# Turning an expert's sorted rows: 32x32 squares on VectorE in place of 128x128 transposes on TensorE

## The edit

SyncE loads a unit's rows by eight transfers in place of one, in pieces of 32 features (128 bytes): features `k*32` to `k*32+31` of each half `c` go to partitions `k*32` to `k*32+31`, the row modulo 32 giving the partition among them. One VectorE transpose of 32x32 squares then makes `xT_unit` in SBUF, features on partitions. ScalarE and VectorE split that in one instruction each. The turn has its place on VectorE behind step `TURN - 1` of the job before the unit. `xT_unit` lies over the router's tables. `s_unit_in` counts 16 for each transfer.

```diff
-                sp.dma_start(xt[u % 2][:, 0:n * D].rearrange("p (t d) -> p t d", d=D),
-                             sorted_dram[slot * P:(slot + n) * P, :].rearrange("(t p) d -> p t d", p=P)).then_inc(s_unit_in[u % 2], 16)
+                for k in range(P // SQ):
+                    rows_of = sorted_dram[slot * P:(slot + n) * P, :].rearrange("(s r) (c k f) -> k r c s f", r=SQ, c=DC, f=SQ)
+                    into = xt[u % 2][k * SQ:(k + 1) * SQ, 0:n * D].rearrange("r (c s f) -> r c s f", c=DC, f=SQ)
+                    for c in range(DC):
+                        sp.dma_start(into[:, c], rows_of[k, :, c]).then_inc(s_unit_in[u % 2], 16)
...
-                    for c in range(DC):
-                        act.activation(xTc_h[b][:, c * WIDE:c * WIDE + w], bank[6 + c][:, 0:w], ACT.Copy).then_inc(s_chunk_high, 1)
+                    act.activation(by_c(xTc_h[b], w), xT_unit[:, 0:DC * w].rearrange("p (c w) -> p c w", c=DC), ACT.Copy
+                                   ).then_inc(s_chunk_high, DC)
...
-                    for c in range(DC):
-                        dve.wait_ge(s_chunk_high, DC * i + c + 1)
-                        cols = slice(c * WIDE, c * WIDE + w)
-                        dve.tensor_tensor(xTc_l[b][:, cols], bank[6 + c][:, 0:w], xTc_h[b][:, cols].bitcast(F32), ALU.subtract
-                                          ).then_inc(s_chunk_low, 1)
+                    dve.wait_ge(s_chunk_high, DC * i + DC)
+                    dve.tensor_tensor(by_c(xTc_l[b], w), xT_unit[:, 0:DC * w].rearrange("p (c w) -> p c w", c=DC),
+                                      by_c(xTc_h[b], w).bitcast(F32), ALU.subtract).then_inc(s_chunk_low, DC)
...
+            def turn_unit(u):                                   # VectorE, from behind(i, m)
+                w = tiles(ROUTED + u) * P
+                dve.wait_ge(s_unit_in[u % 2], 16 * DC * P // SQ * (u // 2 + 1))
+                at_least(dve, s_chunk_high, DC * (ROUTED + u) if u else 0)
+                at_least(dve, s_chunk_low, DC * (ROUTED + u) if u else 0)
+                dve.transpose(xT_unit[:, 0:DC * w], xt[u % 2][:, 0:DC * w]).then_inc(s_unit_turned, 1)
+
             def behind(i, m):
+                if routed(i + 1) and m == TURN - 1:
+                    turn_unit(i + 1 - ROUTED)
...
-            def turn_unit(u):                                   # TensorE, from chunk(i)
-                n = tiles(ROUTED + u)
-                pe.wait_ge(s_unit_in[u % 2], 16 * (u // 2 + 1))
-                if u == 0:
-                    pe.wait_ge(s_ranks_read, 1)
-                else:
-                    pe.wait_ge(s_chunk_low, DC * (ROUTED + u))
-                for c in range(DC):
-                    for j in range(n):
-                        mm = pe.transpose(bank[6 + c][:, j * P:(j + 1) * P], xt[u % 2][:, j * D + c * P:j * D + (c + 1) * P], ident)
-                mm.then_inc(s_unit_turned, 1)
```

More of the change, by code:

```diff
@@ L20 @@
 E = 8
+SQ = 32
 HID = 768
@@ L166, in build @@
         zx_h, zx_l = sb("zx_h", DC * WIDE, F32R), sb("zx_l", DC * WIDE, F32R)
+        tables_at = place[0]
         m8_all = sb("m8_all", TILES * E)
@@ L180, in build @@
         rs2 = sb("rs2", 4)
+        tables_end = place[0]
         zrow = sb("zrow", D)
@@ L208, in build @@
         assert place[0] <= nc.sbuf_usable_end, (place[0], nc.sbuf_usable_end)
+        xT_unit = nc.alloc_sbuf_tensor_at("xT_unit", [P, DC * WIDE], F32, offset=tables_at)
+        assert tables_at + DC * WIDE * 4 <= tables_end
         place[0] = zx_at
@@ L1430, in chunk @@
                         ranks()
-                    if routed(i + 1) and m == TURN - 1:
-                        turn_unit(i + 1 - ROUTED)
                     if i == HALF_2 and m == 1:
```

## The computation

```
x = x + (adj @ (layernorm(x) @ weight) + bias)              # adj 3327 x 3327, x 3327 x 256
n = layernorm(x)
scores = softmax(n @ gate_w.T); best two of 8 experts per row
swiglu_e(n) = silu(n @ w1[e].T) * (n @ w3[e].T) @ w2[e].T    # 256 -> 768 -> 256
x = x + sum over the two experts of score * swiglu_e(n) + swiglu_shared(n)   # shared: 1536 hidden
```

## The kernel as it stood

| | |
|---|---|
| time, median of 3 runs | 1009.43 us (1009.31 to 1009.44) |
| profiled execution, its time / its span | 1009.78 / 1008.0 us |
| TensorE busy (matmul) | 998.3 us, 99% of the span |
| VectorE / ScalarE / GpSimd busy | 530.0 / 367.4 / 380.5 us |
| DMA packets | 56265, of them 6048 under 512 B |
| share of TensorE in the chain that ended last | 96% |

### Its profile

The page is one execution under the profiler, slowest core; times in us unless marked ns, Lnnn a source line. Parts: engine busy times, 40 slices in busy tenths (PEclk is TensorE's granted clock), DMA queues, the critical chain, the costliest instruction groups (busy, mean ns, idle before and its releaser), DMA issues.

```text
span 1008.0 us, 14933 instructions
## 1 busy us (share of the span) xinstructions
PE 998.3 (99%) x5669; PEld 879.0 (87%) x5669; DVE 530.0 (53%) x1023; ACT 367.4 (36%) x612; POOL 380.5 (38%) x408
## 2 busy tenths in 40 slices
PE   9999999999999999999999999999999999999998
PEld 4478888889998888998989999998989898888898
DVE  5466575657646464444444444444444444655554
ACT  5434434334343433333333333333333333333332
POOL 0033252453462037727071625435170706533330
PEclk9999999999999999999999999999999999999999
DMA  9578878778723024422231525252322311322220
GB/s 347 151 209 240 242 214 265 247 216 252 232 109 110 2 85 145 147 90 64 89 117 58 167 72 193 69 189 61 107 79 74 110 37 33 105 63 63 63 64 32
DMA packets 56265, 131.38 MB, mean 130 GB/s; under 512 B 6048, under 2 KB 31008, under 8 KB 56192
## 3 DMA queue, kind: packets, MB, share of 16 engines
q1 hardware_dynamic: 45776, 99.59, 32.2%
q0 software_dynamic: 10416, 30.81, 8.6%
HBM read 92.11 MB, written 38.27 MB: 129 GB/s over the span
## 4 chain that ended last, share of the span: by engine, by line
PE 96%; DVE 2%; ACT 1%; issue 0%; DVEq 0%; ACTq 0%
PE bank L1375 45%; PE bank L1401 23%; PE bank L1285 18%; PE bank L1278 4%; PE bank L1304 2%; PE bank L1416 1%; DVE adj_l L889 1%; DVE zx_l L898 1%; PE bank L1320 1%; PE bank L1336 1%; PE bank L1343 1%; PE bank L1335 1%; ACT zx_h L720 0%; DVE g L1165 0%; DVE xTc_l L953 0%
## 5 line engine op out<-in xcount | busy, mean ns | idle before, releaser
L1375 PE MATMUL bank<-xTc_h,W 128*128 128x512 f32 (+2 forms) x1488 | 458.6, 370 | 0.0
L1375 PEld LDWEIGHTS bank<-xTc_h,W 128*128 128x128 f32 x1488 | 277.4, 189 | 34.2
L1375 PE MATMUL bank<-xTc_l,W 128*128 128x512 f32 (+2 forms) x744 | 275.0, 370 | 0.0
L1165 DVE TENSOR_TENSOR g<-bank,sil 128x512 f32<-128x512 f32 (+2 forms) x186 | 116.5, 626 | 267.2 <-ACT sil L797 266.8
L1401 PE MATMUL bank<-W,gT_h 128*128 128x256 f32 x1302 | 244.5, 285 | 1.6 <-DVE gT_l L1178 1.5
L797 ACT ACTIVATE sil<-bank 128x512 f32<-128x512 f32 (+2 forms) x186 | 101.6, 546 | 338.6 <-PE bank L1375 338.6
L1401 PEld LDWEIGHTS bank<-W,gT_h 128*128 128x128 f32 x1302 | 209.8, 190 | 13.7 <-DVE gT_l L1178 5.5
L1285 PE MATMUL bank<-adj_h,xn_hl 128*128 128x512 f32 (+1 forms) x624 | 187.8, 376 | 3.2 <-DVE adj_l L889 3.2
L1401 PE MATMUL bank<-W,gT_l 128*128 128x256 f32 x651 | 184.1, 283 | 0.0
L1178 DVE TENSOR_TENSOR gT_l<-g,gT_h 128x512 fp32r<-128x512 f32 (+2 forms) x185 | 136.7, 739 | 81.8 <-ACT gT_h L803 81.8
L803 ACT ACTIVATE gT_h<-g 128x512 fp32r<-128x512 f32 (+2 forms) x185 | 107.5, 581 | 133.6 <-DVE g L1165 132.5
(11 more groups left out here) (119 smaller groups left out, 642.1 us busy)
## 6 DMA issues: line engine op xcount, KB each, us to landing
adj_raw<-adj_in SPq DMA_DIRECT2D x65, 512.0 KB, 4.3
raw_w<-experts_in SPq DMA_DIRECT2D x30, 768.0 KB, 4.4
adj_raw<-adj_in SPq DMA_DIRECT2D x26, 384.0 KB, 4.1
sorted_dram<-zrow POOLq DMA_DIRECT2D x54, 128.0 KB, 4.1
sorted_dram<-zrow POOLq DMA_DIRECT2D x20, 256.0 KB, 4.6
xt<-sorted_dram SPq DMA_DIRECT2D x8, 512.0 KB, 3.9
y_dram<-y_ring SPq DMA_DIRECT2D x8, 512.0 KB, 3.8
xt<-sorted_dram SPq DMA_DIRECT2D x8, 384.0 KB, 5.2
```

The source lines that it names most:

```text
L1165: dve.tensor_tensor(g[b][:, 0:n * P], bank[2 * b + 1][:, 0:n * P], sil[b][:, 0:n * P], ALU.mult).then_inc(s_chunk_product, 1)
L1375: mm = pe.matmul(dst[:, 0:n * P], w, moving, start=(k == 0), stop=(k == 3 * DC - 1))
```

## A guess before measuring

TensorE was taken to bound the routed stage; removing 114 transposes at 0.095 us saves 10.8 us, giving 998.6 us. With 0 to 3 us allowed for loads and stalls, the forecast was 999.6 us, range 997.6 to 1004.5 us.

## On the chip

New time over old: 0.9878, so faster.

| | before | after |
|---|---|---|
| time, median | 1009.43 us (1009.31 to 1009.53, 4 runs) | 997.11 us (996.8 to 997.56, 4 runs) |
| ratio | | 0.9878, 95% interval 0.9866 to 0.989 |
| profiled execution, its time / span | 1009.78 / 1008.0 us | 996.98 / 995.2 us |

The kernel became 12.3 us faster, more than forecast. From the page of the changed kernel: the span, the busy time by engine, the packets, and the chain that ended last by engine.

The account below looks back on a forecast made before the run.

Parts of the forecast that it names:

- TensorE limits the routed stage, and all of the transposes' time lies on the path: Routed stage: TensorE is busy throughout, so removing its 114 transposes, 10.8 us, shortens the path that sets the end.
- A transpose costs 0.095 us, 10.8 us in all: TensorE, routed stage: six overlapping transposes stand in 0.57 us, 0.095 us each; 114 removed save 10.8 us.
- VectorE's turn takes 1.1 to 1.3 us and fits in its idle time: VectorE, behind a job's third pair of operations: one turn takes 1.1 to 1.3 us, with some 1.7 us idle left.
- The first unit's load is in time if a small piece costs a quarter of a large one, 8.2 us at most: First load of the routed stage, issued at 437.0 us: at quarter cost, eight times the pieces take at most 8.2 us.
- 0 to 3 us for the small pieces and for small stalls: Loads and VectorE, routed stage: allowance of 0 to 3 us for a slow first load and small stalls.
- The other side, about 1015 us: Routed loads: pieces costing like 1 KB ones stall VectorE and TensorE, 1 us at 17 units; slower by over 0.2%: 0.09.

## Afterwards

### Why the prediction was wrong

The time fell by 12.3 us to 997.1 us, where 10.8 us of gain less about 1 us of losses were forecast, 999.6 us with a floor of 997.6. The main cause of the gain is as forecast: the 114 transposes of TensorE are gone, from an engine that has nothing to spare. With these transposes taken out of the kernel before, and nothing else changed than the waits for them, the time was 997.35 us; the changed kernel takes 997.11 us. The size was off.

- **TensorE limits the routed stage, and all of the transposes' time lies on the path: right.** Between the traces the lead grows at the 17 turns by 12.16 us, and at no other place of that stage.
- **A transpose costs 0.095 us, 10.8 us in all: wrong, the step that failed.** It is 12.16 / 114 = 0.107 us in the mean. The 0.095 came from one turn of six transposes, from the start of the first at 466.49 us to the start of the next matmul at 467.06 us. But the distance between starts leaves out that the matmuls behind the group come slower. The first two matmuls of the down-projection behind that turn begin at 467.06 us and the third at 467.38 us, 0.32 us later; the same pair without a turn ahead of it takes 0.24 us (471.37 to 471.61). TensorE's timeline in the trace of before (start, duration, instructions) at a turn of eight, at that third matmul, and at the pair without a turn:

```profile
443.97 1.03 PE L1416 MATMUL bank<-consts,xt 128*128 128x128 f32 x8
444.76 0.49 PE L1401 MATMUL bank<-W,gT_h 128*128 128x256 f32 x2
445.08 0.29 PE L1401 MATMUL bank<-W,gT_l 128*128 128x256 f32 x1
...
467.38 0.28 PE L1401 MATMUL bank<-W,gT_l 128*128 128x256 f32 x1
...
471.37 0.40 PE L1401 MATMUL bank<-W,gT_h 128*128 128x256 f32 x2
471.61 0.28 PE L1401 MATMUL bank<-W,gT_l 128*128 128x256 f32 x1
```

The turn of six costs 0.57 + 0.08 = 0.65 us by that, and the leads of the two traces show 0.62 to 0.63. For eight transposes it is 0.79 + 0.08 = 0.87 us (443.97 to 444.76, then a pair of 0.32), and the leads show 0.86. Behind all 17 turns the pair takes 0.32 us. The distances between starts add up to 11.0 us over the 17 turns (0.79 for eight, 0.57 for six, 0.13 for two) and the slower pairs to 1.4 us, 12.4 us in all, close to the 12.16 us of the leads. So of the 1.4 us that were missing, about 0.2 us lay in taking one group of six for all and the rest in the matmuls behind the groups. The trace of before held this; it was read to the wrong end point. Why the pair is slower is not shown.
- **VectorE's turn takes 1.1 to 1.3 us and fits in its idle time: right.** It took 1.24 us for 1,024 columns, and VectorE idled 0.32 us more before its next product at the tightest place, a 3-tile job; the forecast had read the idle time of a 4-tile job, where the turn took 0.97 us and 1.26 us were left. The new work is not free everywhere: with TensorE's transposes run as well, VectorE's split of the next unit met GpSimd's weight split, and the kernel lost 0.3 us in each of eight jobs (1011.67 us). The page "SBUF — State Buffer" of the Trainium skill, section "SBUF: two separate sides", says that VectorE, in an operation with two SBUF inputs, and GpSimd, in one that reads SBUF, take a shared port pair in turns, each for a whole instruction. The trace of that run agrees: an operation of VectorE of 0.69 us took 1.77 us and ended at 479.47 us, 0.55 us behind one of GpSimd's that ran until 478.92, and that one took 1.87 us instead of 1.29 beside a split of VectorE that ran until 477.77.
- **The first unit's load is in time if a small piece costs a quarter of a large one, 8.2 us at most: right.** A 128-byte piece took 0.0126 us of a DMA engine and a 1 KB packet 0.055 us, 0.23 of it. VectorE's first turn began at 445.57 us, right behind the operation ahead of it, with no wait for the load. In the run with TensorE's transposes kept, TensorE stood until 443.39 us for this load, whose first transfer was issued at 436.29 us: it took some 7.1 us, too long by 0.3 us for TensorE's old place and 2 us less than VectorE needed. The page "DMA: Bandwidth & Descriptors" of the Trainium skill, section "Why small descriptors are slow (HBM only)", gives three cycles of overhead on each packet beside one for each 32 bytes; as an estimate from that page (4 + 3) / (32 + 3) = 0.20, and the trace shows 0.23.
- **0 to 3 us for the small pieces and for small stalls: too much.** The sum took about 1 us of it. With the loads in 1 KB rows again and all else as in the changed kernel the time was 996.79 us, not distinguishable from 997.11. The 2.5 us between 999.6 and 997.1 are thus about 1.4 us of the mis-sized transposes and about 1 us of this allowance.
- **The other side, about 1015 us, if a small piece cost as much as a large one and VectorE waited at its loads:** the condition did not hold, as the ratio was 0.23.

### What to carry to other kernels

Here the work taken off an engine that never idles was worth its whole price, as what replaced it fitted in the idle time of others; what matters is where that idle time lies in a step, as VectorE, 54% busy, had only 0.32 us left at one place. The price of a group of short instructions is read from the same operation behind it, once with and once without the group ahead, not from the start of the group to the start of its successor. A transpose by squares of 32 with the rest of the turn done by the layout of a load asks for small pieces; with loads issued up to two units ahead these cost nothing that could be measured here (997.11 us with them, 996.79 us without).

### What was not expected

At the start of the shared expert's second half the trace of the kernel before has a stretch at a lower clock. The window is given with busy time by engine, the granted clock, the DMA share and GB/s:

```profile
837.00:840.60 3.60, 3.60 (x10) 2.84 (x9) 0.00 (x0) 0.00 (x0) 3.39 (x4) 0.53 0.02 5
```

The granted clock is 0.53 in the mean there, so nearly all of it at the lower of the two levels (1.2 GHz), behind an idle time of TensorE of 1.46 us. The changed kernel's trace has the same 1.46 us of idle time, and then the full clock:

```profile
824.00:828.00 4.00, 4.00 (x20) 3.28 (x20) 0.98 (x2) 0.60 (x1) 3.72 (x4) 1.00 0.02 4
```

Its lead at VectorE's product grows by 1.9 us to 14.80 us there (842.16 against 827.36 us), and is back at 12.80 us half a job later (854.84 against 842.04 us). TensorE reaches the next wait earlier and stands there; its waits from 800 to 860 us (us in total, times, longest):

```profile
PE bank L1420 <- DVE gT_l L1187: 3.2, 2, 1.7
```

The 1.46 us are one of these two, 1.7 us the other, which the trace of the kernel before lacks. The chain of waits of the changed kernel runs over this stretch through GpSimd's split of the last weights and the gather behind it to VectorE (start, duration, what; pieces left out):

```profile
824.12 0.63 POOL W L611
824.82 1.29 POOL W L613
...
834.95 0.58 POOL W L611
...
837.44 1.08 POOL gathered L687
...
838.83 2.79 DMA gathered<-y_dram,pos
...
842.04 0.69 DVE g L1174
```

So the lower clock cost the kernel before nearly nothing, as GpSimd's work set the time at which the stage went on. In the changed kernel VectorE's product comes 17.92 us behind the start of GpSimd's split (824.12 to 842.04 us); in the trace of before, with the clock down, it is 17.80 us (837.04 to 854.84). The changed kernel with loads in 1 KB rows had the clock down too (0.58 from 824 to 828 us), and it is 17.60 us; the kernel before without the transposes had the full clock, and it is 18.17 us. The times say the same. Of the 15 later runs of the kernel before, 8 have a granted clock of 0.998 in the mean of the span and a median of 1009.45 us, and 7 have 1.0 and a median of 1009.25 us: 0.2 us, where the lead had grown by 1.9 us. A stretch of 3.6 us at 0.53 takes 0.0017 from that mean, so the 0.998 fits this stretch, though only the profiled runs show where the clock was down. The clock thus fell in some runs of one and the same kernel and not in others; what decides it, with the same idle time ahead, stays open.
